# Score matmuls on one half of the partitions, from a single Q tile, with maxima that alternate between even and odd heads

### Which function is being tuned?

```python
scores = jnp.einsum('bqhd,bkhd->bhqk', q, k)      # q, k: (b, 512, 16, 8)
attn = jax.nn.softmax(scores, axis=-1)
out = jnp.einsum('bhqk,bkhd->bqhd', attn, v)
```

### What does the change do?

Q becomes one tile, laid out as K is. A score matmul contracts partitions 0-47 for an even head and 64-111 for an odd one (48 rows), and 0-50 or 64-114 (51 rows) with the maxima, whose three rows now lie in 48-50 for even heads and 112-114 for odd ones. The maxima's tiles are taken in an order in which even and odd heads alternate; the second pass has alternated already. The zero fill of the two Q tiles goes.

```diff
-PRODUCTS = HALF + SLOT
-ROWS = PRODUCTS + 3
+MAX_ROWS = 3
+ROWS = SLOT + MAX_ROWS
...
+def max_unit(n):
+
+    return n // 8 * 2 + n % 2, n // 2 % NT
...
-                tile, pairs = (k.Q[e], k.K)[s], HP // 2
+                tile, pairs = (k.Q, k.K)[s], HP // 2
...
-            sp.dma_start(k.Q[row // 2][PRODUCTS:ROWS, h, :], k.maxT[g % 2][3 * row:3 * row + 3, :])\
+            lo = HALF * (row // 2)
+            sp.dma_start(k.Q[lo + SLOT:lo + ROWS, h, :], k.maxT[g % 2][3 * row:3 * row + 3, :])\
...
-                h, t = n // NT, n % NT
-                pe.matmul(k.bank(f % 2), k.Q[h % 2][0:PRODUCTS, h // 2, t * P:(t + 1) * P], k.K[0:PRODUCTS, h // 2, :],
+                h, t = max_unit(n)
+                lo = HALF * (h % 2)
+                pe.matmul(k.bank(f % 2), k.Q[lo:lo + SLOT, h // 2, t * P:(t + 1) * P], k.K[lo:lo + SLOT, h // 2, :],
                           start=True, stop=True).then_inc(k.max_full.sem, 1)
...
-        pe.matmul(k.core_bank(n % CORE_BANKS), k.K[0:ROWS, h // 2, kt * P:(kt + 1) * P], k.Q[h % 2][0:ROWS, h // 2, :],
-                  start=True, stop=True).then_inc(k.sc_full.sem, 1)
+        lo = HALF * (h % 2)
+        pe.matmul(k.core_bank(n % CORE_BANKS), k.K[lo:lo + ROWS, h // 2, kt * P:(kt + 1) * P],
+                  k.Q[lo:lo + ROWS, h // 2, :], start=True, stop=True).then_inc(k.sc_full.sem, 1)
...
-            h, t = n // NT, n % NT
+            h, t = max_unit(n)
...
     steps.done(eng.memset(k.K[:, :, :].rearrange("p h t -> p (h t)").bitcast(I32), BF16_ONES))
-    for e in range(2):
-        steps.done(eng.memset(k.Q[e][:, :, :].rearrange("p h t -> p (h t)").bitcast(I32), 0))
...
-    k.Q, k.K = [sb(f"Q{e}_", [P, HP, S], BF16) for e in range(2)], sb("K", [P, HP, S], BF16)
+    k.Q, k.K = sb("Q", [P, HP, S], BF16), sb("K", [P, HP, S], BF16)
```

More of the change, by code:

```diff
@@ L45 @@
 SLOT = SLOTS * D
-PRODUCTS = HALF + SLOT
-ROWS = PRODUCTS + 3
+MAX_ROWS = 3
+ROWS = SLOT + MAX_ROWS
 GROUPS = 4
 GH = H // GROUPS
-GROUP_MAX = 3 * GH
+GROUP_MAX = MAX_ROWS * GH
 FF = 4 * C
@@ L67 @@
 BF16_ONES = 0x3F803F80
-IDENT_SET, GAINS_SET, QK1_SET = 4, {"a": 12, "b": 21, "c": 23}, 19
-CS_SET, QK0_SET, F_SUMMED = 1, 4, 8
+IDENT_SET, GAINS_SET, QK1_SET = 4, {"a": 12, "b": 19, "c": 21}, 17
+CS_SET, QK0_SET, F_SUMMED = 1, 2, 6
 LAYERS = "afbgsqcr"
```

### What did one profiled run look like?

The page is one execution under the profiler, slowest core; times in us unless marked ns, Lnnn a source line. Parts: engine busy times, 40 slices in busy tenths (PEclk is TensorE's granted clock), DMA queues, the critical chain, the costliest instruction groups (busy, mean ns, idle before and its releaser), DMA issues.

```text
span 786.3 us, 8424 instructions; the slowest of 8 cores (770.6 to 786.3 us)
## 1 busy us (share of the span) xinstructions
PE 565.1 (72%) x2755; PEld 245.8 (31%) x2755; DVE 584.0 (74%) x1169; ACT 364.5 (46%) x649; POOL 144.0 (18%) x151
## 2 busy tenths in 40 slices
PE   3159677889853798699896776478447897999675
PEld 1102122324320432123332545157223322232235
DVE  6758984868485989388747967998768885774496
ACT  2104554566730265456768522644030475667431
POOL 4600540000120011000003532345310020000111
PEclk9556879999986888799999978669776799999987
DMA  5420022000033001400000000000031013000000
GB/s 132 82 79 1 1 81 82 1 2 1 1 90 99 1 2 38 124 2 2 1 2 1 1 0 1 1 0 1 1 118 43 1 55 109 1 1 2 1 0 28
DMA packets 21532, 23.38 MB, mean 30 GB/s; under 512 B 4624, under 2 KB 19056, under 8 KB 21488
## 3 DMA queue, kind: packets, MB, share of 16 engines
q1 hardware_dynamic: 21488, 22.84, 10.1%
HBM read 12.57 MB, written 9.96 MB: 29 GB/s over the span
## 4 chain that ended last, share of the span: by engine, by line
PE 38%; DVE 29%; DMA 10%; issue 9%; SPq 5%; ACT 5%; POOL 2%; DVEq 0%; ACTq 0%; POOLq 0%
DVE nm L621 9%; PE ps L431 8%; PE ps L389 8%; PE ps_core L408 7%; DMA K<-parts 5%; DMA Q<-maxT 3%; DMA parts<-work 3%; SPq L347 3%; DVE work L205 2%; SPq L337 2%; PE ps L362 2%; PE ps L681 2%; DVE work L903 2%; PE ps L698 2%; ACT work L510 1%
## 5 line engine op out<-in xcount | busy, mean ns | idle before, releaser
L621 DVE TENSOR_REDUCE nm<-ps 128x1 f32<-128x512 f32 x384 | 251.7, 685 | 107.8 <-PE ps L389 105.2
L510 ACT ACTIVATE work<-ps_core 128x512 f32<-128x512 f32 x384 | 215.5, 596 | 140.3 <-PE ps_core L408 138.7
L389 PE MATMUL ps<-K,Q 112*128 112x512 bf16 x384 | 166.8, 439 | 82.6 <-DMA K<-parts 49.2
L408 PE MATMUL ps_core<-Q,K 115*128 115x512 bf16 x384 | 152.6, 408 | 15.7 <-ACT work L510 8.5
L431 PE MATMUL ps<-work,vx 128*16 128x512 f32 x768 | 106.9, 630 | 2.1 <-ACT work L510 1.9
L389 PEld LDWEIGHTS ps<-K,Q 112*128 112x128 bf16 x384 | 38.2, 101 | 177.7 <-DVE nm L621 107.0
L195 POOL TENSOR_SCALAR ln_var<-ln_mv 128x4 f32<-128x4 f32 x22 | 4.8, 219 | 429.1 <-DVE ln_mv L187 354.6
L408 PEld LDWEIGHTS ps_core<-Q,K 115*128 115x128 bf16 x384 | 36.9, 100 | 121.2 <-ACT work L510 80.5
L909 DVE TENSOR_TENSOR_SCAN work<-work 128x512 f32<-128x512 f32 x32 | 53.5, 1673 | 0.9
L870 POOL TENSOR_TENSOR work<-work 128x512 f32<-128x512 f32 x32 | 40.6, 1269 | 44.9 <-DVE work L909 44.9
L781 PE MATMUL ps<-work,s_sel 96*128 96x512 bf16 x64 | 23.2, 435 | 28.6 <-DVE work L903 22.3
(11 more groups left out here) (182 smaller groups left out, 755.8 us busy)
## 6 DMA issues: line engine op xcount, KB each, us to landing
parts<-work SPq DMA_DIRECT2D x12, 384.0 KB, 3.2
Q<-parts SPq DMA_DIRECT2D x24, 192.0 KB
K<-parts SPq DMA_DIRECT2D x24, 192.0 KB
parts<-work SPq DMA_DIRECT2D x12, 256.0 KB, 3.2
parts<-work SPq DMA_DIRECT2D x12, 128.0 KB, 3.2
Q<-maxT SPq DMA_DIRECT2D x96, 3.0 KB
x<-in_x SPq DMA_DIRECT2D x2, 256.0 KB, 3.8
out<-x SPq DMA_DIRECT2D x2, 256.0 KB, 2.7
```

Of the source, the lines that this page charges most:

```text
L389: pe.matmul(k.bank(f % 2), k.Q[h % 2][0:PRODUCTS, h // 2, t * P:(t + 1) * P], k.K[0:PRODUCTS, h // 2, :], start=True, stop=True).then_inc( ...
L408: pe.matmul(k.core_bank(n % CORE_BANKS), k.K[0:ROWS, h // 2, kt * P:(kt + 1) * P], k.Q[h % 2][0:ROWS, h // 2, :], start=True, stop=True).t ...
L510: act.activation(k.pr[:, u % PROBS, :], k.core_bank(u % CORE_BANKS), ACT.Exp, scale=SOFTMAX_SCALE)\
L621: dve.tensor_reduce(k.nm[:, t, g, place:place + 1], k.bank(max_bank("scores", n)), AX_X, ALU.max)\
```

### What were the times without the change?

| what | value |
|---|---|
| time, median of 3 runs | 787.57 us (783.7 to 787.63) |
| profiled execution: span of the slowest core | 786.3 us |
| its mean granted TensorE clock | 0.850 |
| TensorE busy | 565.1 us (72%) |
| VectorE busy | 584.0 us (74%) |
| ScalarE busy | 364.5 us (46%) |
| chain that ended last, TensorE / VectorE / DMA | 38% / 29% / 10% |

### What happened to the run time?

New time over old: 1.0823, so slower.

The changed kernel takes 849.97 us (median; 847.16 to 857.2) where the kernel before takes 787.34 us: ratio 1.0823, 95% interval 1.078 to 1.0866. It is 8% slower, and the prediction of 779 us (765 to 793) is wrong in direction.

What follows compares the result with a forecast made beforehand. VectorE was taken to bound maxima alone, TensorE (97% busy) to be the busier engine in joint stretches. From 787.6 us, 12 saved by overlap and 4 lost to array switches gave about 779 us, range 765 to 793.

Steps and rivals of the forecast that it cites:

- Maxima alone: Where only one batch takes maxima, VectorE's gapless reductions set the pace and the change can bring nothing.
- Two matmuls on different halves: Score matmuls on partitions 0-50 and 64-114 run side by side, the second costing almost nothing.
- The pair before the values: In joint stretches, only the score pair just before the values counts: 0.1 to 0.2 us per cycle, 8 to 15 us.
- Changes between half and whole array: Half-array scores next to whole-array transposes pay 0.1 us at some 50 places on the path, 3 to 5 us.
- The removed zero fills: Dropping Q's memsets (two of 1.77 us on VectorE, two on GpSimd) brings nothing; VectorE's next product waits for ScalarE's copy.
- counter-case: Halves don't overlap, or overlap idles TensorE and its clock falls in more joint stretches: 798 us; chance of slower 0.20.

### Why was the prediction wrong?

The main cause: a score matmul that contracts 48 or 51 rows instead of 112 or 115 gets TensorE a lower granted clock in the joint stretches (where one batch's maxima meet the other's exponentials), and at the half clock the matmuls there take nearly twice as long: a group of eight value matmuls 1.91 us instead of 1.05 us. The mean clock went from 0.861 to 0.765 and the time from 787.34 to 849.97 us. With the kernel before and fewer rows as the only change to the matmuls (65 instead of 112 and 115, from partition 0, same placement and order; the maxima's subtraction left out and the exponential's scale changed) the kernel took 839.09 us at a clock of 0.78, and with 96 rows, the rest as with 65, 790.72 us at 0.85. Those 31 rows hold data of the odd heads; the kernel with thirteen rows of zeros has more rows and no more data. With the change kept and thirteen rows of zeros added to each matmul of the second pass, work that adds nothing to the result, it took 829.78 us at 0.80.

Point by point:

- **Maxima alone are set by VectorE, so nothing is gained there: right.** From 47 to 66 us the clock is 0.50 and VectorE busy 16.84 us after, against 0.50 and 16.45 us before.
- **Two matmuls on different halves run side by side: right.** At half clock two maxima take 0.61 us together, as long as one. When every head was put on the same half, no pair overlapped and the kernel took 966.4 us; so with 48 and 51 rows the overlap is worth over 100 us against one half alone (966.4 - 849.97).
- **The pair before the values is worth 0.1 to 0.2 us of a cycle, 8 to 15 us in all: wrong in size.** A cycle runs from one group of eight value matmuls to the next. With four maxima and four matmuls of the second pass in it, its median at full clock is 3.29 us after and 3.30 us before. Four scores are through early, then TensorE waits for VectorE (0.56 us in such a cycle of the slowest core), and VectorE's 0.81 us without work and 2.48 us of reductions are what they were. The pair just before the values hardly ever overlaps: in 83 of 85 such cycles its two matmuls do not start together (in the same cycle they are 0.23 us apart). In cycles with three maxima the gain shows (2.90 us against 3.11 us); they are few.
- **Changes between half and whole array cost 0.1 us at some 50 places, 3 to 5 us: about right.** With the maxima alone on half the rows, next to a second pass on the whole array, neighbours started 0.32 us apart instead of 0.22 us, and the kernel took 860.2 us. In the changed kernel a full-clock cycle with four whole-array transposes rose from 3.58 to 3.82 us. The kernel before has 120 of these on eight cores, 15 per core, which makes an estimate of 15 x 0.24 = 3.6 us.
- **The removed zero fills bring nothing: right.** VectorE's next product waits 5.67 us for ScalarE's copy after the change, where it waited 1.01 us, and starts at 16.23 us, no earlier than before (15.39 us).
- **The step that failed is the term that wasn't in the sum: the clock.** The prediction took the joint stretches at full clock and left the sum at that; the lower clock stood only in its counter-case, with idle time as the reason and 798 us as the price. The reason was wrong: with one half used for all heads, so that nothing overlaps, TensorE was busy 15.00 of 15.00 us at a clock of 0.50; what the runs showed in its place is the number of contracted rows (0.85 with 96, 0.78 with 65, at the same matmuls otherwise). The price was too small: on the eight cores 245 groups of value matmuls ran at half clock after, 44 before, 25 more per core. A cycle at half clock takes 5.19 us (median) instead of 3.60 us, so an estimate is 25 x 1.59 = 40 us of the 63 us lost. The rest was not taken apart.

The Trainium skill, page TensorE: Matmul & The Clock Gate, Part 1, has the clock gate set by how busy TensorE has been recently. By that rule read as time in use, a stretch of 15.00 of 15.00 us busy would run at full clock; the trace shows 0.50, so here the measurement decides, and busy time alone does not say which clock is granted. The same page's Part 3 lets matmuls in different row groups run concurrently; the trace agrees, two maxima in 0.61 us.

What stays open: one half without pairs is 127 us slower than 65 rows of the whole array, more than 14 to 17 rows suggest beside the 48 us between 65 and 96. The two differ in placement and in the data too, and this wasn't taken apart. Open too is why 31 rows fewer cost 48 us there and the first 16 to 19 fewer cost some 4 us. Nor was it tried whether 112 rows in which the zeros come from K would do as well.

### What carries over to other kernels?

Rows that contract zeros aren't waste by themselves: at equal columns a matmul of 115 rows takes as long as one of 48 at the same clock (0.39 us each, side by side in one timeline), and zero rows can bring the clock up (0.765 to 0.80 with thirteen of them). Before contraction rows are cut in a stretch that TensorE shares with other work, look at the granted clock there; if it is at the full level, price what every other matmul of the stretch costs at half of it. The overlap of two halves brought nothing at full clock here (3.29 against 3.30 us), as TensorE then waited for VectorE, so look first at what else sets the cycle. Half-array matmuls that alternate with whole-array ones cost time of their own: with the maxima alone on half of the rows the kernel took 860.2 us.

### What did the runs show of the hardware?

- The granted clock follows the rows contracted, zero rows included, at the same number of instructions and columns: 0.85 with 96 rows and 0.78 with 65 (the 31 rows hold data of the odd heads); 0.765 with 51 rows in the second pass and 0.80 with 13 rows of zeros added to them.
- TensorE busy without a gap (15.00 of 15.00 us) can stay at the half clock when its score matmuls use 48 and 51 rows on one half; one core stayed at 0.50 from 19 to 237 us, where the kernel before has 0.82.
- Matmuls of 512 columns on the two halves of the partitions start together and end together (two in 0.61 us at half clock, as long as one); each step between a half-array and a whole-array matmul adds 0.10 us (0.32 against 0.22 us).
- Added work can cost less than nothing: 13 rows of zeros in 384 matmuls of each core made the changed kernel 20 us faster (829.78 against 849.97), while a second issue of the same 384 matmuls raised the clock to 0.79 and made it slower (875.09).
